# Two-layer GNN on one core: in the softmax round, ScalarE copies the picked unit's messages to SBUF, and the next lap's picks wait for that copy

## What was changed

In ScalarE's `front` of a dense unit, a second activation copies the messages from `psD` to `m[:, 0, :]` in SBUF, right behind the one that makes the logits. It first waits until the multiplication of the dense unit one lap before has read that buffer. VectorE's multiplication of a dense unit reads the copy in place of the PSUM bank. TensorE's first picks of a lap wait for the copy alone, in place of the multiplication and the logits.

```diff
         def _(act):
-            for s in (m_ready, so_ready, oh_act, logit_ready, pen_ready, bend_ready, exp_ready):
+            for s in (m_ready, so_ready, oh_act, logit_ready, pen_ready, bend_ready, exp_ready, message_kept):
                 act.sem_inc(s, CREDIT)
...
                 nc.scalar.activation(psL[:, :], message_bank(j)[:, :], ACT.Copy, scale=t_col[:, 0:1]).then_inc(logit_ready, 1)
+                if dense(j):
+                    act.wait_ge(weighted_ready, freed(v, LAP))
+                    nc.scalar.activation(m[:, 0, :], psD[:, :], ACT.Copy).then_inc(message_kept, 1)
...
             def picks(i, j):
                 q, x = j // LAP, j % LAP
                 if x == 0:
-                    pe.wait_ge(weighted_ready, freed(i * TURN + j, 1))
-                    pe.wait_ge(logit_ready, freed(i * TURN + j, 1))
+                    pe.wait_ge(message_kept, i * LAPS + (q + CREDIT))
...
                 dve.wait_ge(exp_ready, done(v))
-                tt(weighted(r), rise, message_bank(j)[:, :], ALU.mult).then_inc(weighted_ready, 1)
+                if dense(j):
+                    dve.wait_ge(message_kept, i * LAPS + (j // LAP + 1 + CREDIT))
+                message = m[:, 0, :] if dense(j) else message_bank(j)[:, :]
+                tt(weighted(r), rise, message, ALU.mult).then_inc(weighted_ready, 1)
```

More of the change, by code:

```diff
@@ L397, in build @@
         logit_ready = sem("logit_ready")
+        message_kept = sem("message_kept")
         pen_ready = sem("pen_ready")
```

## The program it belongs to

```python
def _L1_gnn_ref(x, edge_index, W1, b1, W2, b2, t):
    N = x.shape[0]
    src, dst = (edge_index[0], edge_index[1])
    msg = jax.nn.relu(x[src]) + EPS
    logits = msg * t
    seg_max = jax.ops.segment_max(logits, dst, num_segments=N)
    seg_max = jnp.where(jnp.isfinite(seg_max), seg_max, 0.0)
    e = jnp.exp(logits - seg_max[dst])
    denom = jax.ops.segment_sum(e, dst, num_segments=N)
    w = e / denom[dst]
    agg = jax.ops.segment_sum(msg * w, dst, num_segments=N)
    out = agg + x
    h = jax.nn.relu(out @ W1 + b1)
    return h @ W2 + b2

h = jnp.maximum(_layernorm(x, axis=-1), 0.0)
x = x + _L0_gnn_ref(h, edge_index, edge_attr_16, ...)   # three rounds
h = jnp.maximum(_layernorm(x, axis=-1), 0.0)
x = x + _L1_gnn_ref(h, edge_index, ...)
```

## The kernel as it stood

| what | us |
|---|---|
| median of 3 runs | 7390.29 |
| the profiled execution's own time | 7372.85 |
| its span | 7371.0 |
| VectorE busy, whole span | 6476.6 |
| TensorE matmul busy, whole span | 6385.1 |
| GpSimd busy, whole span | 5396.7 |
| ScalarE busy, whole span | 2938.6 |

### Profiler output for the unedited kernel

How to read it: one execution, slowest core, us unless ns; L and a number is a source line. 1 busy time by engine, 2 the same in 40 slices (tenths; PEclk the granted TensorE clock), 3 DMA queues, 4 the chain that set the end, 5 groups by cost and what they waited for, 6 DMA issues and landing times. The chain is left out here.

```text
span 7371.0 us, 160410 instructions
## 1 busy us (share of the span) xinstructions
PE 6385.1 (87%) x50295; PEld 3581.2 (49%) x50295; DVE 6476.6 (88%) x9624; ACT 2938.6 (40%) x4203; POOL 5396.7 (73%) x5604
## 2 busy tenths in 40 slices
PE   2799999999799999999789999999967888888886
PEld 2355555555455555555455555555534444444444
DVE  4799999999599999999779999999977999999996
ACT  1243443334233433333333334333324554555553
POOL 3777777777677777777677777777757777777773
PEclk9899999999799999999889999999978999999996
DMA  9244444444244444444324444444423444444442
GB/s 363 73 121 120 119 121 118 119 111 116 58 118 115 115 118 119 112 115 119 95 74 116 120 116 118 120 120 113 117 72 111 133 131 129 135 130 134 131 136 91
DMA packets 1184318, 886.83 MB, mean 120 GB/s; under 512 B 804099, under 2 KB 956742, under 8 KB 1183878
## 3 DMA queue, kind: packets, MB, share of 16 engines
q1 hardware_dynamic: 749878, 384.15, 18.8%
q0 software_dynamic: 179824, 190.12, 12.4%
q10 hardware_dynamic: 254304, 308.44, 11.9%
HBM read 507.75 MB, written 374.35 MB: 120 GB/s over the span
## 5 line engine op out<-in xcount | busy, mean ns | idle before, releaser
L718 POOL DMA_INDIRECT G<-table,idx x5200 | 4978.7, 957 | 1657.4 <-issue 1599.3
L1076 PE MATMUL psN<-oh,pieces 128*64 128x512 bf16 x37632 | 4336.8, 388 | 164.2 <-DVE big L1583 164.2
L1395 DVE TENSOR_SCALAR oh<-away 128x1026 bf16<-128x1026 int16 (+1 forms) x5961 | 3318.7, 619 | 116.3 <-PE psB L1076 19.3
L1076 PEld LDWEIGHTS psN<-oh,pieces 128*64 128x64 bf16 x37632 | 2126.5, 111 | 2127.5 <-DVE oh L1395 192.3
L860 ACT ACTIVATE psN<-pre 128x512 f32<-128x512 f32 x588 | 353.8, 602 | 2748.8 <-DVE pre L1436 2623.1
L1442 DVE TENSOR_TENSOR_SCAN sT<-keep,sT,psN 128x512 f32<-128x512 uint8 x588 | 747.7, 1272 | 57.2 <-ACT psN L860 54.1
L1427 DVE TENSOR_TENSOR_SCAN afill<-keep,afill,psV 128x512 f32<-128x512 uint8 x588 | 748.0, 1272 | 53.6 <-PE psV L1099 48.7
L848 ACT ACTIVATE oh<-apart 128x1026 bf16<-128x1026 bf16 x613 | 650.7, 1062 | 249.7 <-PE psB L1076 146.4
L844 ACT ACTIVATE apart<-away,lane_minus 128x1026 bf16<-128x1026 int16 x613 | 696.2, 1136 | 89.2 <-DVE away L1387 85.0
L1107 PE MATMUL psB<-At,wc 32*128 32x512 f32 x984 | 364.9, 689 | 271.9 <-DMA At<-attr 151.0
L1085 PE MATMUL psS<-ident,sT 128*128 128x128 f32 x2364 | 416.4, 302 | 123.3 <-DVE sT L1442 123.3
(11 more groups left out here) (155 smaller groups left out, 4051.4 us busy)
## 6 DMA issues: line engine op xcount, KB each, us to landing
V<-start_rows SPq DMA_DIRECT2D x1176, 128.0 KB
sums<-So ACTq DMA_DIRECT2D x1176, 128.0 KB
numden<-So ACTq DMA_DIRECT2D x392, 256.0 KB
G<-table,idx POOLq DMA_INDIRECT x5200
near<-layer_rows SPq DMA_DIRECT2D x103, 513.0 KB
start_rows<-So SPq DMA_DIRECT2D x32, 1617.0 KB, 14.0
keep<-keep_d SPq DMA_DIRECT2D x264, 192.0 KB
maxima<-big ACTq DMA_DIRECT2D x196, 256.0 KB
```

The source lines that it names most:

```text
L718: pool.indirect_dma_start(out=G[:, g, k, h, :], out_offset=None, in_=table, in_offset=bass.IndirectOffsetOnAxis(ap=idx[:, q, c + 2 * k + h ...
L1076: ins = pe.matmul(bank[D * h:D * h + D, :], pieces[:, a, s, :], oh[:, n, h, 0:UE], start=(bank is psD and a == 0 and s == 0), stop=False, ...
L1395: ts(hot_rows(oh_at(q, a), late), away_rows(q, late), float(a), None, ALU.is_equal).then_inc(oh_ready, 1)
```

## Forecast, written ahead of the run

The prediction took VectorE to set the softmax round's pace, with GpSimd close behind. From 7390 us it took off 6 us of VectorE's waits for TensorE, counting the copy as nothing: 7384 us, 8 in 10 between 7371 and 7394.

## Timing with the edit

New time over old: 1.0061, so slower.

The changed kernel takes 7433.39 us (median of 4 runs, 7430.45 to 7440.75) against 7388.59 us before (4 runs, 7386.28 to 7391.75): ratio 1.0061, 95% interval 1.0048 to 1.0073. It is slower by about 45 us. The profiled execution of after took 7440.75 us; that of before, 7372.85 us, lies 16 us under its median, so the two traces differ by 68 us, more than the medians do.

What follows compares the result with a forecast made beforehand.

Steps and rivals of the forecast that it cites:

- VectorE sets the pace, and hardly waits for TensorE: Softmax round: VectorE is busy 276.9 of 300 us and waits for TensorE only 2.7 us in 500.
- The first picks end 5.2 us sooner: Lap's first picks: start about 6720.1 instead of 6725.9, but late one-hots hold their end near 6730.3, 5.2 us sooner.
- 6 us gained from VectorE's waits for TensorE: Softmax round: VectorE's waits for TensorE total 9 us over 1,680; two thirds, 6 us, taken as the gain.
- The copy is free: ScalarE: 32 copies of 0.64 us add 20 us to a half idle engine, nothing on the path.
- GpSimd is close behind, at 51.5 us a lap against 52.3 for the consumers: Softmax round: issuing GpSimd's fetches takes 51.5 us a lap, against about 52.3 us that the consumers need.
- Slower would need ScalarE's copy to delay VectorE: Slower case: ScalarE's copy delays VectorE, for 20 us at most, giving 7410 us; chance of slower 0.06.

## Looking back

### Why the prediction was wrong

**The main cause.** The change moves TensorE's stretch of low clock from picks that had time to spare onto picks that had none. (A lap is six units of edges, a turn two laps; the picks are the one-hot matmuls that gather the rows of a lap's sixth, dense unit, spread in groups over the lap, and a front is the transposes of another unit's fetched rows.) Before, TensorE idles 5.8 us ahead of a lap's first picks, the granted clock falls to 0.50 there, and those 66 matmuls take 9.6 us; VectorE waits for them only 2.7 us in 500. The second group follows at full clock, mostly in 7.3 us. After, the first picks start 6 us earlier but in parts, behind VectorE's one-hots, with gaps of 1.0 to 2.8 us, and TensorE stands idle behind them until the next front may start, mostly 4.0 us in one lap of a turn and 6.8 us in the other. The low clock now falls on the second group, 3.5 us a lap in place of 0.2. It takes 8.7 us in one lap of a turn and 9.3 us in the other, and it ends 2.0 us later against VectorE's work. From there to the turned sums of the lap's fourth unit TensorE shows no idle time in which to catch up, ScalarE's copies, stores and exponentials of the fifth unit follow directly, and VectorE waits for them 1.86 us a lap, 0.18 us before. The lap grows from 52.93 to 54.88 us in the traces, and the medians grow by 45 us. 32 laps of 1.95 us would be 62 us: the traced round itself is 61 us longer (1766.7 against 1705.5), more than the medians show. Why the medians differ less than the two traces stays open; the profiled execution of before lies 16 us under its median.

With matmuls of zeros that keep TensorE at clock 1.00 and fill only idle time, the kernel with early picks took 7381.5 us, ratio 1.0000 to the kernel before (0.9991 to 1.0010). With 8 such matmuls, 1.7 us, ahead of the second picks of the kernel before, with no other edit, it took 7424.85 us, 44 us more than the 7380.61 that the kernel before took beside it. The first shows that the clock is the cause, the second that a lengthening of this size in this place costs what was lost.

**Where the prediction stood.** It forecast 7384 us, between 7371 and 7394, with 6 in 100 for slower.

- *VectorE sets the pace, and hardly waits for TensorE.* This is the step that failed. VectorE was busy 277 of 300 us, and its waits for other engines were short. But a short wait isn't slack on the other side. Before the change, at the lap's fifth unit the multiplication started 0.04 us behind the end of its exponentials (6714.71 + 0.58 against 6715.33), 0.07 us on average. The chain behind them, first unit's multiplication, front, the second to fourth groups of picks with the turned sums behind each, ScalarE's copies and stores, exponentials, was as long as VectorE's own work between the same two multiplications. The second picks ended 2.0 us later and VectorE waited 1.7 us more, so all but some 0.3 us of the delay reached the end (an estimate from these two averages). Leaving 22 of the second group's matmuls out of the changed kernel brought it back to 7385.3 us; leaving 22 of the first group's out left it at 7437.5 us, against 7390.6 before.
- *The clock was left out.* The prediction used the row with 66 matmuls in 9.58 us without asking why they were slow, when the same 66 take 7.32 us in the next unit. It priced the moved work, and not what the move does to the clock of the work behind it. The Trainium skill, TensorE: Matmul & The Clock Gate, section "A second HAM failure mode: psum-queue depth-cycling", says that frequent small idle times between groups of matmuls make the clock swing between its two levels and cost throughput between bursts. The trace agrees in kind: the groups in parts with gaps of 1.2 and 2.5 us are followed by 3.80 us for 18 matmuls, where 2.13 us are had at clock 1.00.
- *The first picks end 5.2 us sooner.* Roughly right: 4.1 us on average. The start is 6.0 us earlier, as forecast (5.8).
- *6 us gained from VectorE's waits for TensorE.* Those waits went, 2.7 to 0.6 us in 500. A new one of 17.2 us outweighed them eight times over. With the loss taken out by the zeros, nothing was left of the gain that could be measured, though the interval there, about 7 us to either side, doesn't exclude 6 us.
- *The copy is free.* Right: 0.59 us each, against 0.64 assumed, and with the copy but the old wait of the picks the kernel took 7384.1 us, ratio 0.9991 (0.9981 to 1.0001). The multiplication from SBUF takes 0.68 us, from PSUM 0.67.
- *GpSimd is close behind, at 51.5 us a lap against 52.3 for the consumers.* The 52.3 stands in no row; the traced laps average 52.93 us before. GpSimd did not bind in the changed kernel: it waits 23.7 us in 500 for index loads, and TensorE never waits for its rows between 5,700 and 7,250 us.
- *Slower would need ScalarE's copy to delay VectorE.* That named the wrong way to be slower. ScalarE did delay VectorE, but through TensorE.

### What to carry to other kernels

When idle time of TensorE is moved, ask where the stretch of low clock will land: its length changed little here, from 7.0 to 7.9 us a lap, and its place decided the time. Before calling one engine the pace, look at each place where it takes another's result and measure by how much that result was early; 0.07 us early at one multiplication in six means that two chains set the pace together. Work that is started earlier in parts helps only if someone waits for its end; otherwise the idle time just moves behind it, nearer to work that matters.

### What the runs showed of the hardware

- Matmuls of zero weights in the idle time held the granted clock at 1.00 in 300 us, where it was 0.91 in the changed kernel and 0.93 before; over 26 laps 0.39 us a lap were left at the low clock, of 7.88. They cost nothing as long as they fitted the gap (ratio 1.0000) and 136 us when they were nearly twice as many.
- The 66 matmuls of a second group took 7.32 us at full clock, and 9.02 us on average in the changed kernel, with 3.48 us of low clock in them.
- Matmuls on 64 columns went one at a time, 0.216 us from start to start; the picks, which alternate between the two halves of the 128 columns, at 7.32 / 66 = 0.111 us. The Trainium skill, TensorEngine Tiling (Array Packing), section "Key Properties", says that tiles of the array work independently of one another; the two rates, nearly 2 to 1, agree. The run with too many zeros had counted on 0.111 us for both: its 40 in a row lasted 8.6 us where 6.9 us were idle.
